# Attention scores in four column tiles of 32 keys, values read in place, and idle products in the front

## What was changed

Each score product of 128 keys becomes four products of 32 keys, in the four column tiles of 32 in which the weighting runs; the same rows, columns and banks come out. The weighting reads its values from `vals` in place, without the copy `vst` and its semaphore; TensorE waits once for `vals`. TensorE's loop over the last three quarters is written out. In the front TensorE gets products whose results are not used, ahead of four of its waits: 8 of 128 columns, then 2, 1 and 4 of 512 columns, all float32.

```diff
-        vst = sb("vst", [P, 2, KT, VW])
...
+            def idle_products(n, of, wide):
+
+                for _ in range(n):
+                    te.matmul(banks[:, 1, 0:wide], ident[:], of, start=True, stop=True)
+
+            idle_products(8, ident[:], P)
             turn_chunk(0)
...
+            idle_products(2, xnT[:, 1, :], CH)
             pe.wait_ge(big_ready, 1)
...
+            idle_products(1, xnT[:, 1, :], CH)
             pe.wait_ge(bound_ready, 1)
             general = pe.value_load(flag[0:1, 0:1], min_val=0, max_val=1)
...
                 g, kt, pr = p // GP, p % GP // 2, p % 2
+                keys = (q // 2) * (2 * GROUPS * CH) + (kt // CT * GROUPS + g) * CH + kt % CT * P
                 for j in range(2):
-                    last = te.matmul(banks[:, 2 * ring_of(p) + j, :],
-                                     kst[:, ds((q // 2) * (2 * GROUPS * CH) + (kt // CT * GROUPS + g) * CH + kt % CT * P, P)],
-                                     qst[:, ds((g * REP + 2 * pr + j) * TOK + q * CH, CH)],
-                                     start=True, stop=True)
+                    asked = (g * REP + 2 * pr + j) * TOK + q * CH
+                    for cg in range(P // VW):
+                        last = te.matmul(banks[cg * VW:(cg + 1) * VW, 2 * ring_of(p) + j, :],
+                                         kst[:, keys + cg * VW:keys + (cg + 1) * VW], qst[:, asked:asked + CH],
+                                         start=True, stop=True)
                 last.then_inc(scores_ready, 1)
...
                 if kt == 0:
-                    pe.wait_ge(vst_ready, u + 1)
-                    if not (isinstance(u, int) and u == 0):
+                    if u:
                         pe.wait_ge(pv_taken, u)
                 for hh in range(REP):
-                    mm = te.matmul(banks[32 * hh:32 * hh + VW, PV_BANK, :], vst[:, g % 2, kt, :],
+                    mm = te.matmul(banks[32 * hh:32 * hh + VW, PV_BANK, :], vals[:, g, (q // 2) * KT + kt, :],
...
+            idle_products(4, xnT[:, 1, :], CH)
+            pe.wait_ge(values_ready, 1)
             pe.wait_ge(rows_set, 32)
             pe.wait_ge(k_stacked[0], N_STACK)
             pe.wait_ge(q_first, N_STACK)
...
-            with te.Fori(1, QUARTERS) as q:
+            for q in range(1, QUARTERS):
                 quarter(q, {p: [step] for p, step in zip(ROUTE_AT, routing(q - 1, lambda t: ROUTE_BANK))})
...
-            def stage_values(q, g):
-
-                ve.tensor_copy(vst[:, g % 2], vals[:, g, ds((q // 2) * KT, KT), :]).then_inc(vst_ready, 1)
```

More of the change, by code:

```diff
@@ L243, in build @@
         shift_stacked = sem("shift_stacked")
-        vst_ready = sem("vst_ready")
+        values_ready = sem("values_ready")
         scores_ready = sem("scores_ready")
@@ L736, in quarter @@
             def quarter(q, route):
-                first = isinstance(q, int)
+                first = q == 0
                 for p in range(SBUFS):
@@ L1020, in values @@
                 dve.wait_ge(vals_zero, 2)
-                link(ve.tensor_copy(vals[:, :, :, 0:HD], banks[:, V_BANK, :].rearrange("p (t g d) -> p g t d", t=TILES, g=GROUPS)))
+                ve.tensor_copy(vals[:, :, :, 0:HD], banks[:, V_BANK, :].rearrange("p (t g d) -> p g t d", t=TILES, g=GROUPS)).then_inc(values_ready, 1)
             moments_of(0)
@@ L1107, in quarter @@
                     if g == 0:
-                        stage_values(q, 0)
                         if not (isinstance(q, int) and q == 0):
@@ L1112, in quarter @@
                         take(q, g - 1)
-                    if g + 1 < GROUPS:
-                        stage_values(q, g + 1)
                     for step in route[g]:
```

## The computation

```python
q = (x @ Wq).reshape(B, T, NUM_HEADS, HEAD_DIM)
k = jnp.repeat((x @ Wk).reshape(B, T, NUM_GROUPS, HEAD_DIM), rep, axis=2)
v = jnp.repeat((x @ Wv).reshape(B, T, NUM_GROUPS, HEAD_DIM), rep, axis=2)
scores = jnp.einsum('bqhd,bkhd->bhqk', q, k) * SCALE
weights = jax.nn.softmax(scores, axis=-1)
out = jnp.einsum('bhqk,bkhd->bqhd', weights, v).reshape(B, T, NUM_HEADS * HEAD_DIM)
return out @ Wo
```

## The kernel as it stood

| | |
|---|---|
| median of 3 runs | 530.42 us (528.37 to 532.52) |
| profiled execution, its own time and span | 528.15 us, 526.4 us |
| TensorE products, busy | 463.3 us (88%), 2,669 instructions |
| ScalarE busy | 326.3 us (62%) |
| of that the exponentials (L564) | 248.4 us, 1,021 ns each, idle before them 28.4 us |
| score products (L715) | 138.8 us busy, 512 instructions |
| weighting products (L730) | 137.2 us busy, 1,024 instructions |
| VectorE busy | 200.9 us (38%) |
| mean granted TensorE clock | 0.95 |

### Its profile

One profiled execution on the slowest core, in us unless ns is written; L12 is line 12 of the kernel. 1 busy time (PEld: TensorE's weight loads), 2 busy tenths in 40 slices (PEclk: granted clock), 3 DMA queues, 4 the chain that ended last, 5 costly groups with the idle time before them and its releaser, 6 DMA issues.

```text
span 526.4 us, 7988 instructions
## 1 busy us (share of the span) xinstructions
PE 463.3 (88%) x2669; PEld 205.5 (39%) x2669; DVE 200.9 (38%) x745; ACT 326.3 (62%) x413; POOL 158.5 (30%) x188
## 2 busy tenths in 40 slices
PE   3849999999999999999999977665999999999464
PEld 1412222242322333223323233343777777776221
DVE  4730200027560165611457238510333334344025
ACT  2749999889899889998899934321323323333005
POOL 4000000000207402055001472470266656666600
PEclk9969999999999999999999988795999999999859
DMA  4377799600001100011000062004355656620082
GB/s 106 95 153 170 161 239 364 244 1 2 0 2 47 35 0 0 0 35 43 0 0 0 20 202 71 7 13 103 111 167 151 181 156 187 190 83 17 20 319 80
DMA packets 50230, 49.68 MB, mean 94 GB/s; under 512 B 6263, under 2 KB 42367, under 8 KB 50202
## 3 DMA queue, kind: packets, MB, share of 16 engines
q1 hardware_dynamic: 45594, 43.22, 28.8%
q0 software_dynamic: 4608, 6.11, 3.6%
HBM read 29.64 MB, written 22.82 MB: 100 GB/s over the span
## 4 chain that ended last, share of the span: by engine, by line
PE 76%; DVE 6%; issue 5%; DMA 4%; ACT 4%; POOL 3%; SPq 1%; POOLq 0%; ACTq 0%
PE banks L730 24%; PE banks L715 23%; PE banks L888 14%; PE banks L907 7%; POOL slots_dram L473 2%; PE banks L875 2%; ACT probs L564 2%; PE banks L765 1%; DMA probs<-routed_dram 1%; POOL routed_dram L482 1%; DMA kst<-ksplit 1%; PE banks L929 1%; PE banks L778 1%; DMA ksplit<-kparts 1%; PE banks L931 1%
## 5 line engine op out<-in xcount | busy, mean ns | idle before, releaser
L564 ACT ACTIVATE probs<-banks 128x1024 f32<-128x1024 f32 x256 | 248.4, 1021 | 28.4 <-PE banks L715 25.9
L715 PE MATMUL banks<-region,kst 75*128 (+1 forms) x512 | 138.8, 387 | 7.5 <-DMA kst<-ksplit 5.5
L730 PE MATMUL banks<-probs,vst 128*32 128x512 f32 x1024 | 137.2, 608 | 1.5 <-ACT probs L564 1.3
L482 POOL DMA_INDIRECT routed_dram<-region x80 | 78.2, 978 | 64.3 <-DVE region L1298 44.5
L715 PEld LDWEIGHTS banks<-region,kst 75*128 (+1 forms) x512 | 40.0, 98 | 143.6 <-issue 119.1
L473 POOL DMA_INDIRECT slots_dram<-rows,slot_u x64 | 62.8, 981 | 78.5 <-DVE slot_u L1236 60.2
L620 ACT ACTIVATE xnT<-banks 128x320 f32<-128x320 f32 x64 | 28.0, 437 | 83.3 <-PE banks L888 83.3
L888 PE MATMUL banks<-region 128*128 128x320 f32 x256 | 77.6, 447 | 1.8 <-ACT region L612 0.9
L1101 DVE COPY attT<-banks 128x512 f32<-128x512 f32 x16 | 11.1, 692 | 134.9 <-PE banks L730 134.9
L462 POOL COPY xfT<-xfTq 128x512 f32<-128x512 f32 x4 | 2.4, 609 | 189.2 <-DVE xfTq L1169 182.4
L888 PEld LDWEIGHTS banks<-region 128*128 128x128 f32 x256 | 46.9, 194 | 25.6 <-issue 10.6
(11 more groups left out here) (183 smaller groups left out, 347.5 us busy)
## 6 DMA issues: line engine op xcount, KB each, us to landing
slots_dram<-blank SPq DMA_DIRECT2D x16, 325.0 KB, 9.6
region<-slots_dram SPq DMA_DIRECT2D x32, 130.0 KB, 2.4
routed_dram<-zeros SPq DMA_DIRECT2D x16, 256.0 KB, 8.3
region<-L_ffn_wg_dram SPq DMA_DIRECT2D x16, 256.0 KB, 3.3
region<-L_ffn_wu_dram SPq DMA_DIRECT2D x16, 256.0 KB, 3.5
region<-L_ffn_wd_dram SPq DMA_DIRECT2D x16, 256.0 KB, 2.8
region<-qsplit SPq DMA_DIRECT2D x9, 384.0 KB
probs<-routed_dram SPq DMA_DIRECT2D x2, 1024.0 KB, 7.8
```

The source lines that it names most:

```text
L482: gp.indirect_dma_start(out=routed_dram[:, :], out_offset=bass.IndirectOffsetOnAxis(ap=yrow[:, k % XR, c:c + 1].bitcast(U32), axis=0), in_ ...
L564: sc.activation(probs[:, p % PBUFS, :], banks[:, s:s + 2, :].rearrange("p a n -> p (a n)"), ACT.Exp, scale=SCALE).then_inc(exp_done, 1)
L715: last = te.matmul(banks[:, 2 * ring_of(p) + j, :], kst[:, ds((q // 2) * (2 * GROUPS * CH) + (kt // CT * GROUPS + g) * CH + kt % CT * P, P ...
L730: mm = te.matmul(banks[32 * hh:32 * hh + VW, PV_BANK, :], vst[:, g % 2, kt, :], probs[:, (p - 1 + hh // 2) % PBUFS, hh % 2 * CH:(hh % 2 + ...
```

## Expected

It took TensorE and ScalarE as level in the attention, with ScalarE the limit after the change. 530.4 us less 15 in the attention and 1 net in the front gives 514 us, 8 in 10 between 508 and 528.

## Timing with the edit

Run time went down by 2.9%.

The kernel after takes 515.7 us (median of 4 runs, 513.97 to 517.32), the one before 531.4 us on the same chip: a ratio of 0.9713, 95% interval 0.9659 to 0.9767. The profiled execution took 516.03 us with a span of 514.3 us. The medians differ by 15.7 us, the two profiled spans by 12.1 us (526.4 and 514.3): the trace of the kernel before is of an execution of 528.15 us, where all of its executions here took 528.0 to 534.5 us.

The account below looks back on a forecast made before the run.

Parts of the forecast that it names:

- The switches of shape cost TensorE time, 0.1 us and more each way: Attention: eight weighting instructions and four score products each hold TensorE about 0.1 us beyond their neighbours' stream.
- 0.85 us each way: Attention, two pairs: estimated TensorE time of the weighting and of the scores, each, once the shape switches are shed.
- ScalarE as the new limit: Attention: with two pairs needing about 1.75 us of TensorE, ScalarE's exponentials become the limit.
- its pace, 1.96 us for two pairs: Attention: ScalarE, when not kept waiting, does four exponentials in 3.91 us, 1.96 us for two pairs.
- TensorE catches up after each interruption within the two pairs it is ahead: Attention, after routing steps and group changes: some 5 of ScalarE's 20 us of waiting stay.
- 15 us forecast for the attention: Attention: gain expected from shedding the shape switches, with some 5 of 20 us of waiting left.
- Idle products in the front, 1 us gained: Front: a clock kept up gives back 2 us, the last four idle products may cost up to 1; net 1 us.
- the 1 us that the forecast allowed: Front: the four last idle products may hold the first score by up to 1 us.
- Copies of the values off the path: Attention: copying the values doesn't lie on the path, since VectorE has room; no gain counted.
- The strongest counter-case, sixteen products that cost more than 0.06 us each: Attention scores: at 0.085 us a product, two pairs cost 0.4 us more, 50 us in all, 580 us; slower given 0.15.

## Looking back

### Why the prediction was right, and which of its steps were not

The forecast was 514 us, in a range of 508 to 528; 515.7 us were measured, a ratio of 0.9713 (0.9659 to 0.9767). A pair is one tile of 128 keys against two heads, with one exponential; the weighting comes after every second pair, so the times here are for rounds of two pairs.

**The main cause is the tile shape that scores and weighting now share.** With the scores alone in tiles of 32 keys (and TensorE's loop written out) the kernel took 517.96 us, a ratio of 0.978; the kernel after with whole scores put back took 528.61 us, 0.998. In both comparisons the scores are worth 12.1 us between first and last exponential. Two products of 64 keys, smaller but of another shape than the weighting's tiles, took 536.66 us, 1.012, with two pairs at 1.98 us. Nor are the products of 32 keys cheaper by themselves: half of the scores of two pairs hold TensorE for 0.44 us in either form where the next product has their shape.

**The switches of shape cost TensorE time, 0.1 us and more each way: right.** The forecast took two pairs from 1.97 to about 1.75 us of TensorE (its 0.85 us each way add up to 1.70). Where TensorE doesn't wait, they take 1.72 us: the weighting 0.85 us, 1.00 before, and the scores 0.87 us, 0.97 before. So a pair of switches costs 0.25 us, and 0.29 us where the scores in products of 64 keys added one. The Trainium skill, in "TensorEngine Tiling (Array Packing)", section "Key Properties", says that a change of tiling mode, and not of the tile alone, drains TensorE. The 1.98 us of two pairs with 64 keys agree that a change of shape has a price; no row here shows a drain itself. The Trainium skill also says, in "TensorE: Matmul & The Clock Gate", section "Part 2: What happens when you issue a matmul", that weight loads are pulled ahead of running products where the row groups don't conflict or the load goes to a background buffer. In the stretches looked at here they ran ahead only where the shape stayed: the scores' first loads 0.43 us ahead during the weighting after, and with their own products before. How much of the price is the drain and how much the late loads was not separated.

**ScalarE as the new limit: right; its pace, 1.96 us for two pairs: wrong.** Four exponentials in 3.91 us before looked like ScalarE's own pace; they were TensorE's, which every second exponential waited for. ScalarE's own pace stood in the same trace, where two exponentials follow a wait:

```profile
108.55 1.94 ACT L564 ACTIVATE probs<-banks 128x1024 f32<-128x1024 f32 x2 [0.47 <-PE banks L715]
```

Less the 1.02 us of one alone, the second starts 0.92 us after the first, so two pairs need some 1.84 us. That is where the kernel after runs: two pairs take 1.83 us, and in 59 of 88 uninterrupted rounds the weighting starts within 0.06 us of the end of the exponential that it needs (before, in none). Of the 0.25 us that TensorE was relieved of, 0.14 us became time; ScalarE took the rest. Busy records that touch don't show that an engine is the limit.

**TensorE catches up after each interruption within the two pairs it is ahead: wrong where interruptions follow one another.** Of ScalarE's 20.0 us of idle time from 45 to 290 us the forecast left 5 us; 15.4 us stayed, over 11 us of them at the steps of the routing that TensorE does between the pairs. Six of the nine steps in a quarter stand in successive rounds of two pairs, and a round with a step of four transposes takes 2.43 us, 2.40 us before: the step's 128x128 shape used to match the scores and now switches on both sides. With three shapes all different (scores in products of 64 keys) it was 2.69 us. Behind the sixth step TensorE did catch up: from 117.21 us on, up to the next step at some 134 us, the exponentials ran with hardly a gap. There are 27 such steps; the other 101 of the 128 rounds at 0.14 us give 14 us, less 27 times 0.03 us: 13 us, an estimate from these rows, and 12.1 us came.

**That the sum came out is in part luck.** The faster exponentials and the idle time that stayed cancelled, so that 15 us forecast for the attention met 13.9 us measured (12.1 us of it by the scores). In the first trace of the kernel after 2.3 us of these were lost to a later start, and its span is 12.1 us under the one before; the medians differ by 15.7 us, as the trace of the kernel before is of an execution of 528.15 us, 3.2 us under its median.

**Idle products in the front, 1 us gained: neither shown nor ruled out.** Without all of them the kernel took 517.13 us beside 516.37 us with them on the same chip, and the intervals overlap. They do shorten the attention by 1.6 to 1.8 us (258.2 and 258.4 us from first to last exponential without, 256.6 us with), as its first products no longer run slowly. But the last four can hold the first score, and by more than the 1 us that the forecast allowed: they took 5.40 us in one trace, with a mean granted clock of 0.72 from 30 to 36 us, and 3.70 us in the other, at 1.00 (windows: busy time and instructions of each engine, then the granted clock, the share of DMA and GB/s; the second line is the second trace, whose products end at 34 us):

```profile
30.00:36.00 6.00, 5.31 (x8) 2.03 (x8) 1.25 (x2) 0.00 (x0) 0.00 (x0) 0.72 0.88 181
```

```profile
30.00:34.00 4.00, 3.74 (x12) 1.55 (x16) 0.82 (x2) 0.00 (x0) 0.00 (x0) 1.00 0.93 181
```

The first score began at 36.0 us in the one and 33.9 us in the other, 33.4 us in the kernel before; the mean of 0.72 is a stretch partly at the lower of the two levels, 1.2 GHz.

**Copies of the values off the path: right.** With the copies kept and the scores in tiles of 32 keys, but no idle products, it is 258.4 us from first to last exponential; with the values in place and no idle products 258.2 and 258.4 us.

**The strongest counter-case, sixteen products that cost more than 0.06 us each: it did not come.** The sixteen score products of two pairs hold TensorE for 0.87 us, 0.054 us each, where four of 128 keys held it for 0.97 us. Four times as many instructions cost nothing here.

What follows the last exponential takes 221.0 to 224.6 us over these traces, and a part of what the kernels' times differ by lies there: the two traces of the kernel after have 221.0 and 224.6 us. What sets it was not tried. The mean granted clock goes with the time: of six executions of the kernel after on one chip the two shortest, 513.77 and 514.66 us, had 0.964, and the longest, 517.53 us, 0.949.

### What to carry to other kernels

Where two kinds of products alternate on TensorE, see whether the second's weight loads start during the first or only with their own products; if the latter, and they differ in tile shape, give them one shape, even at four times the instructions (here 0.25 us of TensorE for two pairs). Then count what else stands between them: every product left in the old shape now switches on both sides. And ask which engine will hold the pace next. Don't read that engine's own pace from records that touch while it is fed by another engine that never rests; read it where its input lay ready, as for two instructions right behind a wait.

### What was not expected of the hardware

An exponential over 128x1024 starts every 0.92 us when its input is ready early (26 in 24.04 us), though one alone is recorded with 1.0 us; fed in step by TensorE they came 0.98 us apart on average.

The eight idle products at the start ran from 2.08 us for 3.78 us, and the first projection at 9.31 us still took 2.04 us, as without them (2.05 us); from 14.79 us on it took 1.10 us. TensorE had rested for 1.4 us and again for 0.8 us in between. The granted clock of 7 to 13 us reads 1.00 in this trace and 0.72 in the second one, where the projection took the same 2.05 us; so the cause of its slowness stays open. The later idle products left the first scores at 1.48 us for 24, where the kernel with the scores alone took 3.60 us for 32 after 5.08 us of rest.
